# Storing each half of a group's hop products in two transfers instead of one

**Profile.** One profiled execution on the slowest core, in us unless ns is written; L12 is line 12 of the kernel. 1 busy time (PEld: TensorE's weight loads), 2 busy tenths in 40 slices (PEclk: granted clock), 3 DMA queues, 4 the chain that ended last, 5 costly groups with the idle time before them and its releaser, 6 DMA issues.

```text
span 4012.3 us, 70340 instructions
## 1 busy us (share of the span) xinstructions
PE 3306.7 (82%) x24884; PEld 2001.8 (50%) x24884; DVE 2499.8 (62%) x5113; ACT 1916.3 (48%) x4609; POOL 2070.8 (52%) x2248
## 2 busy tenths in 40 slices
PE   5666667777766666666699999999999999999998
PEld 3334334444443444444455655656556565555564
DVE  4333333333443344333588888898888888888885
ACT  1333333233333333333466666666666666666664
POOL 4555545554555555555245545455454554545444
PEclk7887778788888878778899999999999999999999
DMA  6777777777777778778555555555555555555542
GB/s 199 248 235 233 243 226 234 243 232 242 249 248 249 253 245 256 243 244 256 192 176 181 167 173 175 165 181 174 170 175 168 180 170 170 176 163 177 170 151 83
DMA packets 409680, 814.15 MB, mean 203 GB/s; under 512 B 100314, under 2 KB 204762, under 8 KB 407284
## 3 DMA queue, kind: packets, MB, share of 16 engines
q1 hardware_dynamic: 303860, 453.05, 35.7%
q0 software_dynamic: 87040, 285.28, 23.6%
q10 hardware_dynamic: 18432, 71.31, 4.7%
HBM read 632.67 MB, written 176.69 MB: 202 GB/s over the span
## 4 chain that ended last, share of the span: by engine, by line
PE 70%; DVE 9%; another core or an unknown queue 8%; issue 6%; ACT 3%; POOL 1%; DMA 1%; SPq 1%; ACTq 0%; POOLq 0%; DVEq 0%
PE psum L1443 15%; PE psum L1605 10%; PE psum L1459 10%; PE psum L1526 7%; PE psum L1556 7%; PE psum L1538 7%; PE psum L1470 5%; PE psum L1585 3%; PE psum L1609 3%; PE psum L1501 2%; PE psum L1413 2%; DVE arena L498 2%; DVE arena L489 1%; DVE arena L1099 1%
## 5 line engine op out<-in xcount | busy, mean ns | idle before, releaser
L674 POOL DMA_INDIRECT arena<-in_L_xattn_rpe_dram,arena x768 | 730.4, 951 | 563.5 <-PE psum L1443 248.2
L1443 PE MATMUL psum<-arena 128*128 128x128 f32 x4352 | 736.9, 319 | 282.9 <-DVE arena L489 92.9
L1443 PEld LDWEIGHTS psum<-arena 128*128 128x128 f32 x4352 | 568.6, 163 | 575.0 <-issue 426.4
L498 DVE COPY arena<-psum 128x416 f32<-128x416 f32 (+15 forms) x512 | 224.0, 441 | 833.0 <-remote 366.8
L1459 PE MATMUL psum<-arena 64*32 64x416 f32 (+7 forms) x8192 | 517.9, 476 | 220.0 <-ACT arena L489 74.0
L498 ACT COPY arena<-psum 128x416 f32<-128x416 f32 (+15 forms) x512 | 200.1, 391 | 904.3 <-remote 386.5
L855 ACT ACTIVATE arena<-arena 128x512 f32<-128x512 f32 (+3 forms) x1024 | 496.9, 556 | 42.4 <-PE psum L1556 39.2
L1605 PE MATMUL psum<-arena 128*128 128x512 f32 x1024 | 494.4, 596 | 3.4 <-DVE arena L1246 1.1
L1196 DVE TENSOR_TENSOR arena<-psum,arena 128x1024 f32<-128x1024 f32 (+1 forms) x384 | 386.9, 1042 | 151.9 <-PE psum L1538 146.1
L665 POOL DMA_INDIRECT arena<-in_L_xattn_rpe_dram,arena x320 | 302.7, 946 | 331.2 <-PE psum L1443 207.4
L489 DVE COPY arena<-psum 128x512 f32<-128x512 f32 x384 | 259.7, 684 | 205.7 <-PE psum L1443 168.1
(11 more groups left out here) (106 smaller groups left out, 4868.4 us busy)
## 6 DMA issues: line engine op xcount, KB each, us to landing
arena<-in_x_dram SPq DMA_DIRECT2D x256, 256.0 KB, 4.3
arena<-gate_rows SPq DMA_DIRECT2D x128, 512.0 KB, 4.4
arena<-in_x_dram SPq DMA_DIRECT2D x512, 64.0 KB
arena<-in_ctx_dram SPq DMA_DIRECT2D x32, 1024.0 KB, 7.5
out_dram<-arena SPq DMA_DIRECT2D x128, 256.0 KB, 2.0
arena<-in_L_xattn_rpe_dram,arena POOLq DMA_INDIRECT x1088
arena<-hop_products SPq DMA_DIRECT2D x128, 128.0 KB, 2.6
arena<-hop_products SPq DMA_DIRECT2D x128, 120.0 KB, 2.5
```

Source lines behind the costliest of these rows:

```text
L498: copy(hop_out[c][:, lo:lo + width], bank(3 + 2 * (v % 2) + i, width)).then_inc(*line.inc(o))
L674: nc.gpsimd.indirect_dma_start(out=rows[v][:, t, :], out_offset=None, in_=rpe[:, :], in_offset=bass.IndirectOffsetOnAxis(ap=here[:, t, v:v ...
L1443: last = nc.tensor.transpose(turn_bank(o)[:, q * P:(q + 1) * P], own[:, q * P:(q + 1) * P], ident)
```

**Old kernel.**

| what | value |
|---|---|
| median of 3 runs | 4006.47 us (3999.86 to 4010.91) |
| the profiled execution's own time | 4014.09 us |
| its span | 4012.3 us |
| PE busy | 3306.7 us (82%) |
| DVE busy | 2499.8 us (62%) |
| ACT busy | 1916.3 us (48%) |
| POOL busy | 2070.8 us (52%) |
| mean granted TensorE clock | 0.908 |
| DMA moved | 814.15 MB, mean 203 GB/s |
| last copy of products (end of the first stage) | starts at 1937.7 us |

**Reference program.**

```python
pos_emb = rpe[hops]                                # 512 x 512 rows of 512
pe = pos_emb.reshape(Sq, Sq, NH, DH)
k_hop = jnp.einsum('bhvc,vmhc->bhvm', qh, pe)      # the hop products
qk = jnp.einsum('bhsd,bhtd->bhst', qh, k_scaled)
C = (qk + k_hop) * D                               # D is causal: m <= v
normalizer = jnp.maximum(jnp.abs(jnp.sum(C, axis=-1, keepdims=True)), jnp.exp(-max_log_D))
h = (C / (normalizer + EPS)) @ vh
# then a norm over each head, the residual, and a routed low-rank feed-forward layer
```

**Change tried.** The semaphore of a buffer's stores becomes two, one for each pair of queries. The halves of SyncE and ScalarE are each stored by two transfers: the first two queries' products behind the second query's copy, the last two behind the fourth's. The first query's copies of the group four later wait for all of them. In DRAM nothing moves: each transfer writes half as long a run of each partition's row.

```diff
-        hop_stored = [sem(f"hop_stored{c}") for c in range(QUARTERS)]
+        hop_stored = [[sem(f"hop_stored{c}_{i}") for i in range(2)] for c in range(QUARTERS)]
...
                 if v == 0:
-                    engine.wait_ge(hop_stored[c], 32 * (n // QUARTERS + 1))
+                    for h in range(2):
+                        engine.wait_ge(hop_stored[c][h], 32 * (n // QUARTERS + 1))
...
-                sp.wait_ge(*dve_h.at(("prod", n, VG - 1)))
-                sp.dma_start(hop_store[s][c][1, k, :, :], hop_out[c][:, width:2 * width]).then_inc(hop_stored[c], 16)
+                for i in range(2):
+                    two = slice(i * width // 2, (i + 1) * width // 2)
+                    sp.wait_ge(*dve_h.at(("prod", n, 2 * i + 1)))
+                    sp.dma_start(hop_store[s][c][1, k, :, two], hop_out[c][:, width:2 * width][:, two]).then_inc(
+                        hop_stored[c][i], 16)
...
                     if evacuated_by(o, 1):
                         hop_copy(act, nc.scalar.copy, act_h, o, 1)
-
-                s, c, k = GROUP[n]
-                act.wait_ge(*act_h.at(("prod", n, VG - 1)))
-                act.dma_start(hop_store[s][c][0, k, :, :], hop_out[c][:, 0:VG * hop_width(n)]).then_inc(hop_stored[c], 16)
+                    if o in (("prod", n, 1), ("prod", n, 3)):
+                        s, c, k = GROUP[n]
+                        i = o[2] // 2
+                        two = slice(i * 2 * hop_width(n), (i + 1) * 2 * hop_width(n))
+                        act.wait_ge(*act_h.at(o))
+                        act.dma_start(hop_store[s][c][0, k, :, two], hop_out[c][:, two]).then_inc(hop_stored[c][i], 16)
```

More of the change, by code:

```diff
@@ L454, in hops_over @@
             for c in range(QUARTERS):
-                engine.wait_ge(hop_stored[c], 32 * (GROUPS // QUARTERS + 1))
+                for i in range(2):
+                    engine.wait_ge(hop_stored[c][i], 32 * (GROUPS // QUARTERS + 1))
             engine.wait_ge(dve_q.sem, dve_q.done(GROUPS - 1, "norm"))
@@ L503, in _ @@
             for c in range(QUARTERS):
-                sp.sem_inc(hop_stored[c], 32)
+                for i in range(2):
+                    sp.sem_inc(hop_stored[c][i], 32)
             for i in range(2):
```

**Estimate beforehand.** The prediction placed the effect in the first stage, with DMA engines 77% busy, mostly gathering, and stores off the path. It summed 4006 + 11 (issues) + 7 (packets) - 12 (smaller bursts) = 4012 us, range 3960 to 4065.

**Effect.** The edit hardly moved the run time (+0.39%).

The changed kernel takes 4017.69 us (median of 13 runs, 4010.25 to 4024.71) against 4000.61 us (13 runs, 3992.84 to 4010.91): a ratio of 1.0039, 95% interval 1.0030 to 1.0049. It is slower by some 17 us.

The account below looks back on a forecast made before the run.

Parts of the forecast that it names:

- the outcome given the best chance (0.36): Whole kernel: a time within 0.3% of before, chance 0.36, against 0.30 for faster and 0.34 for slower.
- the stores aren't on the path: First stage: a buffer is rewritten some 44 us after its store's issue, so starting half earlier frees nothing waited for.
- a new issue of 0.34 us in the middle of a group: ScalarE's stream, first stage: 128 more issues ahead of turned-tile copies, 44 us at most, a quarter counted: 11 us.
- twice the packets cost 7 us: Store queues, first stage: 2 x 14336 more packets at 20 ns, 36 us of engine time, a fifth showing: 7 us.
- smaller bursts give back 12 us: DMA queues, first stage: stores come in smaller bursts, so gathers wait less behind them, a gain of 12 us.
- its rival: First stage: spreading store bursts returns a tenth of 591 us of unknown waits, some 30 us: 3976 us; no separate chance.

**Why the time came out so.**

The main cause: each group's stores are four transfers instead of two, and an extra store transfer costs the first stage some 60 ns, whichever of the two queues it is on. 256 more of them are the 17 us (17.1 us / 256 = 67 ns by the medians, 61 ns by the ratio of 1.0039). What shows it: storing only ScalarE's half in two transfers cost half of the loss (1.0021), and so did SyncE's half alone (1.0020); issuing all four transfers at the group's end cost no less (1.0050); and making the packets half as long inside one transfer cost nothing (1.0001). The price hardly depends on the bytes: splitting only the narrow groups' stores, with a quarter of the bytes, cost 1.0039, and only the wide groups' 1.0030, with overlapping intervals. The single prices run from 40 to 121 ns, and 57 to 62 ns lies within the interval of each of these kernels.

The prediction said 4012 us, 6 above its 4006 us of before, with a range of 3960 to 4065; 4017.69 us was measured, 17 us above the 4000.61 us of before. The range, 2.6% wide, is wide for a change of this size, and the outcome given the best chance (0.36), a time within 0.3%, is not what came: the loss is 0.39%, its interval 0.30% to 0.49%. Point by point:

- That the stores aren't on the path, because a buffer is wanted again only 44 us after its store is issued, and that nothing is gained there. This held where the trace was looked at: in the changed kernel the first copy of a 512-wide group into its buffer followed ScalarE's previous copy without idle time.
- That ScalarE's stream, with a new issue of 0.34 us in the middle of a group, costs 11 us. The hold-up is in the trace (copies of turned tiles 0.41 us late), but it is not the main cost: with ScalarE's stores left as they were and SyncE's half split, half of the loss was there, and with all new stores issued by SyncE 1.0026 of 1.0039. The difference, 0.0013 or some 5 us, is within the intervals' overlap, and splitting ScalarE's half cost no more than splitting SyncE's (1.0021 and 1.0020). So the term was probably too large, though the intervals don't exclude it.
- That twice the packets cost 7 us: 20 ns of engine time a packet besides its bytes, of which a fifth would show. The engine time was about right where packets were halved inside one transfer (two halves of 92 ns for one of 164 ns), but none of it showed: that kernel took 4012.02 us against 4010.13 on its chip, 1.0001 (0.9992 to 1.0010). In the changed kernel two halves of 82 ns took about as long as one of 160. The count was low too: the packets of ScalarE's queue went from 18432 to 36864 and not to 32768. And the DMA engines' share was 0.76 in the profile, where the prediction read 77%.
- That smaller bursts give back 12 us, since gathers wait less behind them, or even 30 us in its rival. Not seen: a gather's packet took 175 ns before and after. Between all four transfers at the group's end (1.0050) and the change (1.0039) lie some 4 us in favour of spreading, within the intervals' overlap.
- What the sum lacked is the one term that matters: a transfer's own price. It counted issue time on the issuing engine and bytes and packets on the DMA engines, and nothing for the transfer as such. What the 256 added transfers cost was measured at 17 us. That the sum still came out slower, and 6 us from the measured time, is luck: two costs that aren't the main one were set against a gain that isn't there, and its 4006 us of before lay 6 us above the median of the longer series.

A rival was that the changed kernel waits for two semaphores instead of one before a group's first copies. The wait took 38 ns instead of 17 on ScalarE and 50 instead of 21 on VectorE, 128 times each, so 6.4 us at most for both and not 17. No kernel had the second wait without the added transfers, but the 512 tiny transfers, added without the second wait, cost 1.0099.

Where inside the chip the transfer's price is paid stays open. In the changed kernel neither the gather packets' time nor the DMA engines' share grew (175 ns; 0.76 and 0.76). One row of TensorE's waits grew clearly, in the stage between 60 and 1900 us: TensorE's weight loads for turning the gathered rows sat idle without a releaser that the profile shows ("issue") for

```profile
PEld psum L1443 <- issue: 413.7, 532, 6.2
```

before, and for

```profile
PEld psum L1451 <- issue: 472.2, 523, 5.2
```

in the changed kernel. It was 403.8 us with the packets halved in one transfer, which lost nothing, and 427 to 513 us in all losing kernels but one: with the narrow groups' stores split it was 406.6. So it goes with the loss in most kernels and isn't shown to be its path.

TensorE's busy time grew too: 1283.14 us for 12753 matmuls against 1270.65 for 12875, 100.6 and 98.7 ns each, at a granted clock of 0.80 instead of 0.82 between its levels of 1.2 and 2.4 GHz. Over whole executions (means) the granted clock is lower in every kernel of the experiments that lost: with ScalarE's half split 0.906, SyncE's 0.908, all late 0.904, against 0.914 of before on that chip; with packets halved in one transfer, which lost nothing, 0.907 against 0.904. Among the 28 executions of the kernel before on the former chip a lower clock also went with a longer time, some 1.3 us for each 0.001. So the clock can be the loss's path or its shadow; no run held the clock fixed. The Trainium skill ("DMA: Bandwidth & Descriptors", Queues, rings and completion order) says that a transfer's semaphore write lands only behind every earlier write of its DMA engine, across queues. By that rule each more completion could tie a moment of the gathers to a store; no run here shows it, and a gather packet of 175 ns before and after doesn't speak for it.

**What to carry to other kernels.**

Count transfers when a stage runs its DMA engines at three quarters and its engines wait for one another in a tight chain: here one more store per group and queue cost some 60 ns of the stage's time each, though its bytes were the same and the issuing ScalarE was busy only a third of the stage (602.40 of 1870 us). Split a store only where something waits for its first half or for its buffer; here the buffer had 44 us to spare. And before a term for packets goes into a sum, look at whether a layout can change the packets without the transfers: it separates the two at once.

**What the runs showed that was not expected.**

- Rows of half the length cost nothing here: 34816 store packets on ScalarE's queue for 18432, ratio 1.0001. The Trainium skill ("Perfetto Trace Analysis", DMA Optimizations) says that transfers under 2 KB carry significant overhead each. Transfers of 64 bytes did here, 77 ns of the kernel's time each; store transfers of 32 KB and more cost about as much.
- Two stores of 64 partitions took 1.4 times the DMA engines' time of one of 128 for the same bytes (13.7% against 9.8% on ScalarE's queue), and the kernel that stores so lost 2.1%, 86 us.
- 512 transfers of 64 bytes made the gathers' packets, 2 KB rows on another queue, a third longer (232 against 175 ns) and raised the DMA engines' share between 60 and 1930 us from 0.76 to 0.96 with hardly a byte more moved. A high share of the DMA engines is thus no measure of what they move.
